# Query packs by selecting matmuls in two layers of a four-block attention kernel, and an earlier store of one attention result

## The chip, the cores and the metric

One NeuronCore of a Trainium2 chip runs the whole program. The metric is the device time of one execution in microseconds (us), lower is better. Engines: TensorE (PE, matmuls; PEld is its weight load), VectorE (DVE), ScalarE (ACT), GpSimd (POOL), SyncE (SP, here only a queue that issues DMAs), and 16 DMA engines that they share.

## What is computed

Four blocks run one after the other on x [2 x 256 x 128] and a context [2 x 512 x 128], all float32. Batch is 2. Each block is built from multi-head attention:

```python
def attention(q_in, kv_in):                 # 16 heads of 8 (CA1: 8 heads of 16)
    q, k, v = heads(q_in @ Wq + bq), heads(kv_in @ Wk + bk), heads(kv_in @ Wv + bv)
    return softmax(q @ k.T * scale + bias) @ v
x = L0(x, ctx)      # SA0 with distance bias, CA0, gated feed forward
x = L1(x, ctx, p)   # CA1, then a recurrence s = silu(s @ A.T) + u_t over 256 tokens, then + mod
x = L2(ctx, x)      # SA2 (mask after the softmax), CA2, relu feed forward
x = L3(x, ctx, m)   # CA3 with a key mask, RMS norms
```

So there are six attention layers, SA0, CA0, CA1, SA2, CA2, CA3, numbered 0 to 5. SA0 and SA2 attend over 256 keys, the others over 512. Layer norms stand between them. In L2 the heads are merged without moving the head axis back, so that the attention's result has to be put in another order (a store to DRAM and a load, "zstore" and "zload").

## The kernel before, in words

**Units.** A unit is one layer for one batch: unit u = 2 * layer + batch. Units 8 and 9 are CA2 for batch 0 and 1 (the change calls unit 8 CA2.0), units 10 and 11 are CA3, units 6 and 7 are SA2. A unit's heads are worked in groups of four. Unit 8 has the groups 28 to 31, unit 9 the groups 32 to 35, unit 10 the groups 36 to 39, unit 11 the groups 40 to 43.

**Query packs.** Float32 products are formed from bfloat16 parts: a query is split into three parts (`qp`, 128 x 3 x 256, written by `qproj` L1387 and `qsplit` L1395 to L1402 on DVE), and six terms (`TERMS`, with part numbers `Q_TERM`) make the 48 rows per head of `q_pack` [128 partitions x 16 heads x 256 tokens]. The move from `qp`, whose partitions are (dimension, head), to `q_pack`, whose partitions are (dimension, term), is made by six DMAs of 64 KB from SP (`qload`, L738), one for each term. Keys are packed in the same way by `kload` (L777). A unit's first score matmul waits for all six (`q_landed`).

**One group.** `scores` (PE L842) writes score tiles of 128 queries x 512 keys into one of three PSUM banks (`ring`); DVE reduces each tile to its row maxima (L1278, `rowmax`), eight tiles for a group of a layer with 512 keys. DVE then splits the negated maxima into two bfloat16 values (`shift_p`, L1286 and L1288), and PE transposes them (`shift`). For the first group of most units ("direct") the transposes (L855) are copied by ACT straight into rows 96 and 97 of `q_pack` (L1122); for the others ACT copies them to `shift_t` (L1127) and a DMA puts them there. A `step` (PE L878, four matmuls into `st_ps`) forms the scores again, transposed and shifted, for 128 keys; ACT takes the exponential (L1111, `probs_e`), and `values` (L915) multiplies by the values. `drain` (L1117), `finish` (PE L967, DVE L1297 and L1300) divide by the sums. In SA2 a `triangle` on POOL (L1530) masks each `probs_e`, and `values` waits for it (L911).

**The ring.** Many small stages (projections, transposes, feed forward) pass through the same three banks in one fixed order: PE may fill a bank only when the bank's last reader has freed it.

**What sets the order.** A planner, `schedule()`, runs when the program is built. It keeps a list of items with what each needs (`needs()`), a cost for each part on its engine (`parts()`), and small preferences (`FIRST`). It puts out the item with the lowest due time next; every engine and the SP queue then executes its share of the items in just this order (`SCHED`). `chain(u)` lists what follows a unit's last group up to the query of unit u + 2. For unit 6: zstore, zload, zadd (L1318), norm, a transpose, then `qproj`, `qsplit`, `qload` of unit 8. For unit 8: the same, then the feed forward, two norms with `tokd` (DVE L1366 and L1368) between them, and the query of unit 10. POOL has `pow` (L1497), `tok`, and two steps of each key split (L1514, L1520) beside the triangles.

**Fillers.** `dense(n)` issues n matmuls of 128 x 512 into a `st_ps` bank that nobody reads (L930). It stands after each score tile of the first group of units 4, 5, 8 and 10 (`BETWEEN`, one matmul), after the `shift` of those groups (three matmuls), and while the query packs of units 8 and 10 are written (`WHILE_WRITTEN`: 6 and 10 matmuls for unit 8, 24 for unit 10).

**The recurrence.** `scan` runs 254 dependent small matmuls and Silus between PE and ACT. DVE and POOL do little in it; POOL clears buffers.

**SP's order** around unit 8 is: query pack of unit 8, `kload` of unit 11 (seven DMAs), the store of unit 7's result (L797), later its load (L803).

## Time and profile before

| what | us |
|---|---|
| three runs before | 621.99, 627.26, 707.47 |
| their median | 627.26 |
| the profiled execution, its own time | 627.03 |
| its span (first to last instruction) | 625.2 |
| PE busy in the span | 549.7 |
| DVE busy | 308.9 |
| ACT busy | 266.4 |
| POOL busy | 123.8 |

The profile is of one execution. Its rows count from the start of the span. "Busy" of PE includes matmuls at either clock, so it is not the same as useful speed. Some 1.8 us of the time lie outside the span. The recurrence fills roughly the stretch from 247 to 384 us; layers SA0 to CA1 lie ahead of it, SA2 to CA3 behind it.

### The profile page before, as it was taken

What the parts mean: (1) busy time and instruction counts of PE and PEld (TensorE: products, weight loads), DVE (VectorE), ACT (ScalarE), POOL (GpSimd) and SP (SyncE); (2) the same over time, 40 slices, a digit from 0 to 9 for tenths busy, and PEclk for the clock granted to TensorE, in tenths of its full rate; (3) what the DMA queues carried; (4) which work ended last, traced back from release to release, by engine and by line L of the source; (5) the groups of instructions that cost most, each with busy time, mean ns of one, the idle gap of its engine ahead of it and who ended that gap; (6) DMA issues with size and microseconds to landing.
All of it is one profiled execution on the core that took longest, in us unless ns stands there. A gap on an engine that the chain in (4) does not pass through costs nothing.

```text
span 625.2 us, 10448 instructions
## 1 busy us (share of the span) xinstructions
PE 549.7 (88%) x3946; PEld 287.8 (46%) x3946; DVE 308.9 (49%) x810; ACT 266.4 (43%) x578; POOL 123.8 (20%) x123
## 2 busy tenths in 40 slices
PE   4899888999988788999999999878888899799884
PEld 3665543346455243555555555544433334244332
DVE  4846488876267532000000000667577894577772
ACT  1246545564433353333333332255615557046553
POOL 9314500011020105910000000035711002010000
PEclk9999998999888988999999998679998999979997
DMA  5711310000220110000000000230140010200000
GB/s 152 290 52 41 79 53 25 2 2 2 77 51 0 43 35 0 2 1 0 1 2 1 0 1 0 78 79 3 18 86 22 15 19 1 43 1 21 7 11 10
DMA packets 41473, 20.78 MB, mean 33 GB/s; under 512 B 19462, under 2 KB 40511, under 8 KB 41280
## 3 DMA queue, kind: packets, MB, share of 16 engines
q1 hardware_dynamic: 38550, 15.42, 10.2%
q10 hardware_dynamic: 2872, 4.68, 2.1%
q8 instruction: 32, 0.52, 0.4%
q14 instruction: 19, 0.16, 0.1%
HBM read 6.54 MB, written 0.79 MB: 12 GB/s over the span
## 4 chain that ended last, share of the span: by engine, by line
PE 56%; DVE 22%; issue 6%; DMA 6%; ACT 5%; SPq 3%; POOL 1%; DVEq 0%; ACTq 0%; POOLq 0%
PE st_ps L923 13%; DVE rowmax L1278 13%; PE st_ps L942 8%; PE st_ps L878 6%; PE o_ps L915 5%; PE ring L842 5%; PE ring L1007 2%; PE ring L819 2%; SPq L738 2%; ACT probs_e L1111 2%; PE ring L1018 2%; DMA z_scratch<-attn 2%; DMA q_pack<-qp 2%; DVE shift_p L1286 1%; PE ring L967 1%
## 5 line engine op out<-in xcount | busy, mean ns | idle before, releaser
L1278 DVE TENSOR_REDUCE rowmax<-ring 128x1 f32<-128x512 f32 (+1 forms) x288 | 183.5, 683 | 37.0 <-PE ring L842 27.4
L1111 ACT ACTIVATE probs_e<-st_ps 128x1024 f32<-128x1024 f32 x144 | 144.7, 1024 | 93.9 <-PE st_ps L878 78.0
L923 PE MATMUL st_ps<-dist_sb,idb_sb 128*128 128x512 bf16 x268 | 104.4, 397 | 0.0
L1224 ACT ACTIVATE w_sb<-st_ps 64x2 f32<-64x2 f32 x255 | 42.1, 165 | 92.2 <-PE st_ps L942 92.1
L842 PE MATMUL ring<-k_odd,q_pack 96*128 96x256 bf16 (+1 forms) x224 | 64.0, 341 | 14.6 <-issue 4.8
L942 PEld LDWEIGHTS st_ps<-w_sb 64*64 64x64 f32 x508 | 47.7, 131 | 59.2 <-ACT w_sb L1224 59.2
L942 PE MATMUL st_ps<-w_sb 64*64 64x2 f32 x508 | 69.4, 204 | 0.4 <-ACT w_sb L1224 0.4
L1458 DVE TENSOR_TENSOR w_sb<-w_sb 64x512 f32<-64x512 f32 x1 | 0.7, 682 | 135.5 <-ACT w_sb L1224 135.5
L1497 POOL TENSOR_TENSOR rs<-ve,half 128x2 f32<-128x2 f32 x20 | 14.1, 704 | 263.7 <-DVE ve L1349 199.5
L878 PE MATMUL st_ps<-q_pack,k_odd 128*128 128x256 bf16 x320 | 54.8, 285 | 3.0 <-ACT probs_e L1111 2.2
L842 PE MATMUL ring<-k_even,q_pack 96*128 96x512 bf16 x128 | 46.4, 389 | 5.6 <-DVE rowmax L1278 3.6
L1514 POOL TENSOR_TENSOR kf<-kf,kp 128x512 f32<-128x512 f32 x8 | 9.3, 1158 | 176.4 <-ACT kf L1159 176.2
L842 PEld LDWEIGHTS ring<-k_odd,q_pack 96*128 96x128 bf16 x224 | 21.3, 103 | 46.0 <-DVE rowmax L1278 21.2
L915 PE MATMUL o_ps<-probs_e,v_even 128*16 128x256 f32 x512 | 41.6, 402 | 0.3
L878 PEld LDWEIGHTS st_ps<-q_pack,k_odd 128*128 128x128 bf16 x320 | 29.7, 101 | 24.9 <-issue 9.0
L1297 DVE RECIPROCAL rden<-ring 128x8 f32<-128x8 f32 x44 | 8.9, 203 | 61.9 <-PE ring L967 61.8
L878 PE MATMUL st_ps<-q_pack,k_even 128*128 128x256 bf16 x256 | 38.7, 277 | 0.5 <-ACT probs_e L1111 0.5
L878 PEld LDWEIGHTS st_ps<-q_pack,k_even 128*128 128x128 bf16 x256 | 22.1, 98 | 20.3 <-issue 11.0
L915 PE MATMUL o_ps<-probs_e,v_odd 128*16 128x256 f32 (+1 forms) x384 | 28.9, 385 | 0.6
L923 PEld LDWEIGHTS st_ps<-dist_sb,idb_sb 128*128 128x128 bf16 x268 | 26.0, 97 | 6.3 <-issue 2.0
L1122 ACT ACTIVATE q_pack<-ring 2x1024 bf16<-2x1024 bf16 x9 | 9.1, 1011 | 42.4 <-PE ring L855 42.4
L930 PE MATMUL st_ps<-dist_sb,idb_sb 128*128 128x512 bf16 x84 | 26.2, 402 | 0.0
(188 smaller groups left out, 662.3 us busy)
## 6 DMA issues: line engine op xcount, KB each, us to landing
q_pack<-qp SPq DMA_DIRECT2D x72, 64.0 KB, 2.0
k_even<-kp SPq DMA_DIRECT2D x24, 128.0 KB
k_odd<-kp SPq DMA_DIRECT2D x24, 128.0 KB, 2.4
w_sb<-in_w ACTq DMA_DIRECT2D x1, 2048.0 KB
k_odd<-kp SPq DMA_DIRECT2D x18, 64.0 KB
tok_sb<-in_toks ACTq DMA_DIRECT2D x1, 832.0 KB, 7.2
q_pack<-shift_t SPq DMA_DIRECT2D x35, 4.0 KB
ctxT_sb<-in_ctx_t SPq DMA_DIRECT2D x1, 512.0 KB, 6.3
```

The lines of the kernel that those rows point to most:

```text
L738: sp.dma_start(q_term(u, n)[:, 0:HEADS[layer] * T].rearrange("p (h t) -> p h t", t=T), qp[b][:, Q_TERM[n], :]).then_inc(q_landed[u], 16)
L819: pe.matmul(dst[:, i * 128:(i + 1) * 128], ones_row[:, :], row_sb[:, ROW[name], :], start=(i == 0), stop=False, skip_group_check=True)
L842: last = nc.tensor.matmul(to, q_rows(u, 0, rows_n)[:, h * T + qt * 128:h * T + (qt + 1) * 128], k_rows(u, 0, rows_n)[:, h * n_keys:(h + 1) ...
L878: last = nc.tensor.matmul(to, k_rows(u, 0, rows_n)[:, h * n_keys + kt * 128:h * n_keys + (kt + 1) * 128], q_rows(u, 0, rows_n)[:, h * T:(h ...
L915: last = nc.tensor.matmul(o_ps[32 * j:32 * j + wide, 0:T], v[:, kt, heads_of(gi)[j], :], e[:, j * T:(j + 1) * T], start=(kt == 0), stop=(k ...
L923: nc.tensor.matmul(st_ps[1][:, 0:512], idb_sb[:, :], dist_sb[:, :, :].rearrange("p t k -> p (t k)"), start=True, stop=True)
L930: nc.tensor.matmul(st_ps[steps % 2][:, 0:512], idb_sb[:, :], dist_sb[:, :, :].rearrange("p t k -> p (t k)"), start=True, stop=True)
L942: nc.tensor.matmul(scan_ps[:, (t - 1) * B:t * B], W("at", S_STATE), G[:, t - 1, :], start=False, stop=(t == T - 1), skip_group_check=True) ...
L1111: nc.scalar.activation(probs_e[n % 3][:, :], st_ps[n % 2][:, :], ACT.Exp, scale=exp_scale(STEPS[n][0])).then_inc(exp_done, 1)
L1224: nc.scalar.activation(G[:, t, :], scan_ps[:, (t - 1) * B:t * B], ACT.Silu).then_inc(scan_g, 1)
L1278: nc.vector.tensor_reduce(rowmax[gi % 2][:, qt, j0:j0 + n], src[:, :].rearrange("p (h k) -> p h k", h=n), AX_X, ALU.max)\
L1497: nc.gpsimd.tensor_tensor(rs[b][:, :], ve[b][:, :], half[:, 0:QT], ALU.pow).then_inc(chain_s[b], 1)
```

## The change

1. The query packs of units 8 and 10 (`PACKED`) are no longer loaded by DMA. A matrix `pick` of zeros and ones is set up by POOL during the recurrence, over weights that are no longer needed. For each pair of heads, six matmuls (three parts, two heads; 128 x 48 weights, 256 columns) select the rows into a ring bank, and ACT copies 48 x 512 values from there into `q_pack`. There are eight such `pack` items for a unit. The scores of group g need pack 2g + 1. Packs 3 to 7 are put behind score tiles 0 to 4 of the unit's first group.
2. `qproj` of unit 8 is put behind the last `values` of unit 7 (`values` 79).
3. Unit 11's `kload` is put behind unit 7's `zload`.
4. Unit 8's `tokd` is put ahead of the `finish` of group 34; step 64 (SA2's first) is put ahead of tile 0 of group 22.
5. Of the fillers, those after a `shift` go (three matmuls for each of units 4, 5, 8 and 10), those of unit 8 go from 16 to 6, those of unit 10 from 24 to 8. The ones between score tiles stay.
6. ACT executes one small Exp right behind the recurrence's last Silu.

```diff
-WHILE_WRITTEN = {(8, 0): 6, (8, 1): 10, (10, 0): 24}
+WHILE_WRITTEN = {(8, 0): 6, (10, 0): 8}
+PACKED = (8, 10)
...
-    query = [("qproj", nxt), ("qsplit", nxt), ("qload", nxt)]
+    query = [("qproj", nxt), ("qsplit", nxt), *([("pack", nxt, i) for i in range(8)] if nxt in PACKED else [("qload", nxt)])]
...
+        "pack": [("PE", 0.65), ("ACT", 0.55)],
...
-            line([("scores", gi, i)], ("qload", u), ("kload", u), *([("scores", gi, i - 1)] if i else [("scores", gi - 1, len(tiles(gi - 1)) - 1)] if gi else []))
+            line([("scores", gi, i)], ("pack", u, 2 * g + 1) if u in PACKED else ("qload", u), ("kload", u), *([("scores", gi, i - 1)] if i else [("scores", gi - 1, len(tiles(gi - 1)) - 1)] if gi else []))
...
+    line([("tokd", 8, "b"), ("finish", GROUP_AT[(9, 2)])])
+    line([("step", 64), ("scores", 22, 0)])
...
-    line([("qproj", 8), ("dense", 8, 0), ("dense", 8, 1), ("scores", GROUP_AT[(8, 0)], 0)])
-    line([("dense", 8, 1)], ("finish", last_group(7)))
-    line([("qproj", 10), ("dense", 10, 0), ("scores", GROUP_AT[(10, 0)], 0)], ("finish", last_group(9)))
+    line([("qproj", 8), ("dense", 8, 0), ("pack", 8, 0)], last_values(7))
+    line([("qproj", 10), ("dense", 10, 0), ("pack", 10, 0)], ("finish", last_group(9)))
+    line([("zload", 7), ("kload", 11)])
+    for u in PACKED:
+        for i in range(3, 8):
+            line([("pack", u, i)], ("scores", GROUP_AT[(u, 0)], i - 3))
...
@@ PE, in the loop over SCHED
+                elif kind == "pack":
+
+                    u, i = item[1], item[2]
+                    layer, b = UNITS[u]
+                    if i == 0:
+                        pe.wait_ge(picks_set, TERMS)
+                    dst = claim(pe, item)
+                    for part in range(PARTS):
+                        if i == 0:
+                            pe.wait_ge(q_parts[b], PARTS * layer + part + 1)
+                        for j in range(2):
+                            last = nc.tensor.matmul(dst[0:TERMS * 8, j * T:(j + 1) * T], pick[:, part, 2 * i + j, :, :].rearrange("p d n -> p (d n)"), qp[b][:, part, :],
+                                                    start=(part == 0 and j == 0), stop=(part == PARTS - 1), skip_group_check=True)
+                    last.then_inc(full(item), 1)
                 elif kind == "shift":
                     shift(item[1])
-                    if GROUPS[item[1]][1] == 0 and GROUPS[item[1]][0] in BETWEEN:
-                        dense(3, STEPS_AHEAD[item])
@@ ACT
+                elif kind == "pack":
+                    u, i = item[1], item[2]
+                    src = filled(act, item)
+                    nc.scalar.activation(q_rows(u, 0, TERMS * 8)[:, 2 * i * T:2 * (i + 1) * T], src[0:TERMS * 8, :], ACT.Copy).then_inc(free(item), 1)
...
+                    nc.scalar.activation(table[:, :], half_b[:, 0:1], ACT.Exp)
@@ POOL, at the end of the scan's item
+                    taken(pool, ("uproj", 4))
+                    taken(pool, ("uproj", 5))
+                    own(nc.gpsimd.memset(w_sb[:, pick_at:pick_at + PARTS * 16 * 8 * TERMS // 2], 0.0))
+                    for n in range(TERMS):
+                        nc.gpsimd.tensor_copy(pick[:, Q_TERM[n], :, :, n], idb_sb[:, :].rearrange("p (d h) -> p h d", h=16)).then_inc(picks_set, 1)
+                    pool.wait_ge(picks_set, TERMS)
```

## Rows read from the trace of the kernel before

**Rows 1.** Stretches: us, busy us of PE, PEld, DVE, ACT, POOL; PEclk; DMA share; GB/s.

```profile
240.00:380.00 140.00, 138.30 (x768) 72.65 (x766) 3.05 (x9) 43.82 (x253) 26.67 (x17) 0.99 0.00 1
...
480.00:516.00 36.00, 32.19 (x260) 13.20 (x258) 32.28 (x70) 20.80 (x28) 0.00 (x0) 1.00 0.11 20
```

**Rows 2.** Chain that ended last, from 438 us: start, us, what.

```profile
438.25 5.32 DMA z_scratch<-attn
...
463.54 6.47 DMA z_scratch<-attn
...
470.02 2.12 DMA z<-z_scratch
```

**Rows 3.** Timeline around unit 8's start: start, us, engine, line, out<-in, count [idle before].

```profile
452.76 0.70 PE L1007 MATMUL ring<-XT,w_sb 128*128 128x256 f32 x2 [0.44 <-ACT XT L1136]
...
453.36 1.16 POOL L1520 TENSOR_TENSOR kp<-kf,kp 128x512 bf16<-128x512 f32 x1
...
454.60 1.47 POOL L1530 TENSOR_TENSOR probs_m<-probs_e,tri_sb 128x512 f32<-128x512 f32 x1
...
456.26 0.42 DVE L1402 TENSOR_TENSOR qp<-qr,qp 128x256 bf16<-128x256 f32 x1
...
458.36 3.89 SPq L777 DMA_DIRECT2D k_odd<-kp  x6
...
459.88 0.39 PE L842 MATMUL ring<-k_even,q_pack 96*128 96x512 bf16 x1 [0.18 <-DMA q_pack<-qp]
...
460.31 4.87 DVE L1278 TENSOR_REDUCE rowmax<-ring 128x1 f32<-128x512 f32 x8 [2.20 <-PE ring L842]
...
472.23 0.42 DVE L1318 TENSOR_TENSOR r<-z,X 128x256 f32<-128x256 f32 x1 [2.83 <-DMA z<-z_scratch]
```

**Rows 4.** Timeline at 467 us; one line's instructions (ns min/median/max).

```profile
467.84 1.04 PE L878 MATMUL st_ps<-q_pack,k_even 128*128 128x256 bf16 x8
...
L1158 ACT ACTIVATE kp<-ring x2: 592/594/597, 402.9 to 444.6; 128x512 bf16<-128x512 f32 x2
```

**Rows 5.** Stretches of 3 us, columns as in rows 1.

```profile
471.00:474.00 3.00, 1.17 (x13) 0.42 (x11) 1.77 (x4) 1.36 (x2) 0.00 (x0) 1.00 0.17 49
...
474.00:477.00 3.00, 2.41 (x27) 1.05 (x19) 2.73 (x11) 0.37 (x1) 0.71 (x1) 0.66 0.00 0
...
546.00:549.00 3.00, 1.85 (x11) 1.09 (x12) 2.76 (x8) 0.41 (x1) 0.47 (x1) 0.60 0.01 3
```

**Rows 6.** Timeline around unit 10's start.

```profile
526.62 0.60 DVE L1359 TENSOR_SCALAR nrm<-r,mv,rs 128x128 f32<-128x128 f32 x2 [0.89 <-POOL rs L1497]
...
528.91 0.41 DVE L1366 TENSOR_TENSOR r<-nrm,tok_sb 128x256 f32<-128x256 f32 x1
...
533.33 0.70 PE L1007 MATMUL ring<-XT,w_sb 128*128 128x256 f32 x2 [0.56 <-ACT XT L1136]
...
535.74 0.43 DVE L1402 TENSOR_TENSOR qp<-qr,qp 128x256 bf16<-128x256 f32 x1
...
538.65 0.46 SPq L803 DMA_DIRECT2D z<-z_scratch  x1
...
540.37 0.39 PE L842 MATMUL ring<-k_odd,q_pack 96*128 96x512 bf16 x1 [1.17 <-DMA q_pack<-qp]
...
542.60 0.42 DVE L1318 TENSOR_TENSOR r<-z,X 128x256 f32<-128x256 f32 x1
```

**Rows 7.** Chain that ended last, at units 4, 5 and 10.

```profile
181.06 1.05 PE st_ps L930 x3
...
220.03 1.39 PE st_ps L930 x3
...
548.55 1.39 PE st_ps L930 x3
```

**Rows 8.** Timeline of ACT at SA2's first exponential.

```profile
409.46 1.28 ACT L1111 ACT_TABLE_LOAD   x1
...
410.99 1.94 ACT L1111 ACTIVATE probs_e<-st_ps 128x1024 f32<-128x1024 f32 x2 [0.25 <-PE st_ps L878]
```

More of the change, by code:

```diff
@@ L334 @@
 IN_RING = {"scores", "shift", "finish", "attnT", "oproj", "nT", "qproj", "kproj", "vproj", "glu", "ffout", "relu",
-           "win", "uproj", "ssm", "xT", "cT", "mod1", "mod2", "flag"}
-FIRST = {"inputs": 3.0, "step": 0.03, "values": -0.6, "shift": 1.24, "finish": 0.5, "drain": 0.5, "triangle": -0.6, "scores": 0.0}
+           "win", "uproj", "ssm", "xT", "cT", "mod1", "mod2", "flag", "pack"}
+FIRST = {"inputs": 3.0, "step": 0.03, "values": -0.6, "shift": 1.24, "finish": 0.5, "drain": 0.5, "triangle": -0.6, "scores": 0.0, "pack": 0.0}
 CHAIN_FIRST, EXTRA_FIRST = 0.51, -0.45
@@ L367, in schedule @@
                 if not (kind == "step" and x[0] in ("step", "values")) and not (kind in ("values", "scores") and x[0] == "drain") \
-                        and not (kind == "values" and x[0] == "values") and not (kind == "scores" and x[0] == "scores") and not (kind == "shift" and x[0] == "shift"):
+                        and not (kind == "values" and x[0] == "values") and not (kind == "scores" and x[0] == "scores") and not (kind == "shift" and x[0] == "shift") and not (kind == "pack" and x[0] == "pack"):
                     t = max(t, done[x] - (1.3 if kind == "ffout" and x[0] == "glu" else 0.0))
@@ L433 @@
         _uses[_k] += 1
-STEPS_AHEAD = {item: sum(i[0] == "step" for i in SCHED[:n]) for n, item in enumerate(SCHED) if item[0] in ("scores", "dense", "shift")}
+STEPS_AHEAD = {item: sum(i[0] == "step" for i in SCHED[:n]) for n, item in enumerate(SCHED) if item[0] in ("scores", "dense")}
 IN_CHAIN = {"stats", "pow", "norm", "tokd", "zadd", "outmul"}
@@ L531, in build_program @@
         q_scale = sb("q_scale", [128, 1])
+        table = sb("table", [128, 1])
         half_b = sb("half_b", [128, 4])
@@ L571, in build_program @@
         chain_s = [sem(f"chain{b}") for b in range(B)]
+        pick_at = W_COLS["w3"][0]
+        pick = w_sb[:, pick_at:pick_at + PARTS * 16 * 8 * TERMS // 2].bitcast(BF16).rearrange("p (a h d n) -> p a h d n", a=PARTS, h=16, n=TERMS)
+        picks_set = sem("picks_set")
         q_parts = [sem(f"q_parts{b}") for b in range(B)]
@@ L832, in scores @@
                 rows_n, n_keys = TERM_ROWS, KEYS[layer]
+                if i == 0 and u in PACKED:
+                    taken(pe, ("pack", u, 2 * g + 1))
                 if g == 0 and i == 0:
-                    pe.wait_ge(q_landed[u], 16 * (TERMS + (layer == SA2)))
+                    if u not in PACKED:
+                        pe.wait_ge(q_landed[u], 16 * (TERMS + (layer == SA2)))
                     pe.wait_ge(k_landed[u], landings(u))
@@ L1380, in _ @@
                     dve.wait_ge(in_first, 64)
-                    if u >= 2:
+                    if u - 2 in PACKED:
+                        taken(dve, ("pack", u - 2, 7))
+                    elif u >= 2:
                         dve.wait_ge(q_landed[u - 2], 16 * (TERMS + (UNITS[u - 2][0] == SA2)))
```

## The prediction, written before the changed kernel ran

> **What bounds the kernel now.** I read the table by stretches first. In the recurrence (240 to 380 us) PE is busy nearly throughout and POOL for 26.67 of 140 us, so what POOL gains there is free up to some 110 us. Behind it no engine rules alone: from 480 to 516 us PE is busy for 32.19 and DVE for 32.28 of 36 us [rows 1]. Work that is added to either shows there, and only waits in front of both can be won. So I looked next at the chain of waits for such places. It runs through the store and load of unit 7's result, 6.47 and 2.12 us; unit 6's store took 5.32 [rows 2]. Then I read the timeline where units 8 and 10 get their queries: DVE stands 2.83 us for unit 7's load [rows 3], and in front of unit 10 PE waits for a query DMA until 540.37 [rows 6]. The scores of units 8 and 10 can't begin before their packs are there. The sum below is made against the profiled execution, 627.03 us (span 625.2, 1.8 outside); the median of the runs shown, 627.26, is practically the same, though they spread from 621.99 up.
>
> **Cost of one pack.** Eight matmuls of 256 columns took 1.04 us, 0.13 each [rows 4]; six take 0.78. The lower bound is half of a 512-column matmul: three of those took 1.39 us when the clock was at half [rows 7], so 0.23 each at full and 0.12 for half the columns, 0.7 for six. I take 0.7. ACT's copy of 128 x 512 float32 from a ring bank into bfloat16 took 0.59 [rows 4]; 48 partitions instead of 128 may make it no cheaper. Sixteen packs are 11 us of PE and 9.5 us of ACT, of which ACT's share is beside its idle time (it has no exponentials to do at either start).
>
> **Start of unit 8, later.** Before, qproj starts at 452.76, POOL's triangle for values 79 runs from 454.60 to 456.07 behind a key split at 453.36, the third query part is written by 456.68, and the first score tile follows at 459.88 [rows 3]. Now qproj stands behind values 79. Nothing in the diff gives that triangle an earlier place on POOL, so I take qproj to start when values 79 has its mask and last matmuls, 456.3, which is 3.5 us later. Were the triangle moved ahead of tok and the key split, it would be under 1. From qproj to the third part took 2.8 us at unit 10 (533.33 to 536.17) [rows 6]; 3.9 at unit 8, where a cast ran beside POOL. With 0.5 for finish 27 in between on DVE the third part is there at 459.6. Pack 0 ends with its last two matmuls 0.3 later, then come two ACT copies of 0.59 with a hop each: the first score tile at 461.4, 1.5 later than 459.88. The six fillers lie in the wait for the third part and cost nothing; without that cover they would cost 1.4.
>
> **Group 28, slower.** Packs 3 to 7 stand between score tiles 0 to 5. A tile (0.23), its filler (0.23) and a pack (0.7) are 1.15 us of PE, against 0.6 of DVE for a tile (eight in 4.87) [rows 3]. Five times the difference is 2.7 us. Group 28's maxima are then ready 4.2 us later, and its first step too.
>
> **Unit 7's result, earlier.** SP issues the store behind seven DMAs of unit 11's keys, from 458.36 for about 4.5 us [rows 3]. With these behind the zload, the store goes out as soon as finish 27 is written, about 458.5; with unit 6's 5.3 us and the load's 2.1 it is there at 466.4, when DVE is in group 28. The wait of 2.83 us at 472.23 goes [rows 3], and so does part of what follows it: PE was busy for only 1.17 of 3 us from 471 to 474, and in the next 3 us its granted clock was 0.66, so part of them at the half level, 1.2 GHz [rows 5]. What is late next is DVE itself: 4.2 us lost at the start, 2.8 us won at the wait, about 1 us won in clock and PE idle time. I take the stretch of units 8 and 9 as 0.4 slower. Its bounds are 3 faster (early triangle, clock kept) and 4 slower (nothing of PE's lost time is made up). Unit 11's keys land 5 us later, but that unit is the last of all. On SP the next items behind them are the shift of group 29 and qload 9, due well after the seven DMAs have been issued at about 468.
>
> **Start of unit 10.** tokd of unit 8 starts at 528.91 though its norm ended at 527.22; DVE had finish 34 ahead of it [rows 6]. It can go 1.6 us earlier, but qproj 10 remains behind finish 35 on PE, so I count 0.8 of that: qproj at 532.5, third part at 535.4. The eight fillers end before that (the 24 reached 539). Pack 0 and 1 and their copies bring the first tile to 537.1 instead of 540.37, 3.3 earlier [rows 6]. But zadd 9 needs a load that SP issued at 538.65 and that takes 2.1 us, so it is there at 540.8 whatever the packs do. DVE passes zadd at 540.8 rather than 542.60 [rows 6]: 1.8 us are kept, and the packs' pace lies beside this wait. If that load were no limit it would be 3.3; if the five packs' 2.7 us all showed, 0.6.
>
> **Fillers behind a shift.** At unit 10 they stand on the chain with 1.39 us, at unit 5 with 1.39, at unit 4 with 1.05 [rows 7]. Behind them in PE's queue wait score tiles and the first step (unit 10), glu (unit 4) and win (unit 5). At unit 8 ACT's copy covers them. I count 1.4 at unit 10 and, of 2.4 at units 4 and 5, 1.8, since a later shift DMA and ACT take up some. Lower bound 0, or below if the clock suffers. Unit 9's chain up to qproj 11 queues on PE and DVE behind the same steps, so unit 11 starts as much earlier as unit 10's first step.
>
> **SA2's first exponential** runs at 410.99, just behind a table load that ended at 410.74 and 0.25 behind the step's matmuls [rows 8]. Moving the step ahead of one tile (two matmuls, at half clock 0.6 on the chain) and the load ahead by 20 us gives 0.6; either alone would give less, as the other would end last. Bounds 0 and 0.9.
>
> The Trainium skill, "ScalarE: Activation LUTs", section "What ACT_TABLE_LOAD costs", puts a switch at about 1.28 us for the load and 1.38 for a drain. The trace shows a load of 1.28 and no idle time of that size around it; an estimate by the page would win 1.4 us more, 620.0 in all.
>
> **POOL's picks.** A memset of 128 x 1152 and six small copies, 5 to 10 us, in a stage where POOL has over 100 us free. Nothing. If they ran behind the scan they would delay pack 0 by that much.
>
> **The sum.** Units 4 and 5 1.8, SA2 0.6, units 8 and 9 -0.4, unit 10's start 1.8 and fillers 1.4, less 0.2 for ACT copies that meet exponentials: 5.0. 627.03 - 5.0 = 622.0 us. Seen against a measurement that can tell about 2% (12.5 us), that is no change.
>
> **Rivals.**
> A: the gains add up. DVE takes up unit 7's result with no loss at the start since the triangle comes early (3.4 more than forecast) and the clock stays up through unit 10's first steps, where it now is 0.60 from 546 to 549 (2 us more) [rows 5]. 616.6. For it: the packs keep PE busy where it waited for a DMA. Against: nothing in the diff moves the triangle.
> B, the other side: the clock falls in the pack phase. PE now waits about 2 us for a triangle, runs for 1, waits for the third part and for two copies, all in front of unit 8, with ten fillers fewer. A fall followed just such a thin stretch (1.17 of 3 us, then 0.66) [rows 5]. At the half level a tile, filler and pack cost 2.3 us instead of 1.15; five are 5.8 us more for a unit, and 3 more in the lead-in. At unit 8 alone 622.0 + 8.0 = 630.0. It decides from about four slow pairs on. Against: the packs are themselves activity of PE, and that fall came where PE had no filler between its waits.
> The Trainium skill speaks for B ("TensorE: Matmul & The Clock Gate", section "HAM oscillation — how this bites in real kernels"): waits between groups of matmuls bring the throttle back, group after group. By that rule the removed fillers are a loss at units 4 and 5 too. The trace agrees so far: 1.17 busy of 3 us, then 0.66 of full speed.
> C: the packs win nothing. Group 36 loses on pace what its start wins, and later in-order queues give back the fillers: only SA2 and units 4 and 5 count, 627.03 - 2.4 + 1.4 for unit 8's late start = 626.0. For it: PE and DVE are both about 90% busy behind the start.
>
> **How the numbers follow.** Forecast 0.5 (619 to 625), A 0.15, B 0.15, C 0.2. The time is the forecast's, 622.0. The range reaches to A's 616 and most of B, 630. Over 2% faster means under 614.7, beyond A: 0.07. Over 2% slower means above 639.6, B at both units and more: 0.03. Within: 0.9.
>
> **What would show it.** After: no L738 DMAs at 454 and 534; qproj 8 at about 456, first tile of unit 8 at 460.5 to 462 (in this trace's time, less what was won ahead), tiles of group 28 about 1.1 us apart, zadd 7 without a wait; first tile of unit 10 about 3 us earlier and zadd 9 waiting on its load; clock 1.00 in the pack phases. It is wrong if pack matmuls show 0.2 us each or more, if qproj 8 comes before triangle 79, or if qproj 11 has not moved by 2 to 4 us against group 36.

## The result, and the profile after

The changed kernel took 630.2 us (median of 20 runs, 623.9 to 714.14) and the kernel before 622.63 (20 runs, 618.56 to 707.47). The ratio is 1.0087, with a 95% interval of 1.006 to 1.0115. In a second set, with 12 runs of the changed kernel (median 625.49) beside 32 of the kernel before (625.57), it was 1.0025 (0.9988 to 1.0061). So it is a little slower, by 0.9% in the first set and by no more than the noise in the second; 622.0 was forecast.

The profiled execution on record took 714.14 us because its whole recurrence ran with PE's clock at half; such executions, which the kernel before has too, are left out of the ratios (not of the medians), so the rows below are from another profile of the same kernel (629.13 us, span 627.3), and where an experiment's profile has such a recurrence, only what lies behind it is read.

Absolute times move by 5 to 6 us with clock falls ahead of the recurrence, which differ between executions of one kernel. So I count from the end of the recurrence (DVE's 64 x 512 add of the state, at 383.08 us in the trace before, at 382.26 after). By that count unit 8's first row maximum comes at 77.23 us before and 77.57 after, and the end at 242.15 and 245.07: 2.9 us are lost there. This start repeats less well than what follows it: in the profile on record, of the same changed kernel, it is 78.96.

Timeline of the changed kernel around unit 8's start (start, us, engine, line, out<-in, count, [idle before <- releaser]), which answers to [rows 3]:

```profile
453.99 0.41 PE L926 MATMUL o_ps<-probs_m,v_self 128*16 128x128 f32 x8 [0.58 <-POOL probs_m L1565]
...
454.33 0.70 PE L1034 MATMUL ring<-XT,w_sb 128*128 128x256 f32 x2
...
457.18 0.43 DVE L1437 TENSOR_TENSOR qp<-qr,qp 128x256 bf16<-128x256 f32 x1
...
457.20 2.17 PE L980 MATMUL ring<-qp,w_sb 128*48 128x256 bf16 x16 [0.16 <-DVE qp L1435]
...
458.10 1.90 ACT L1240 ACTIVATE q_pack<-ring 48x512 bf16<-48x512 f32 x3 [3.24 <-PE ring L980]
...
459.40 0.39 PE L857 MATMUL ring<-k_even,q_pack 96*128 96x512 bf16 x1
...
459.82 4.28 DVE L1311 TENSOR_REDUCE rowmax<-ring 128x1 f32<-128x512 f32 x7 [2.22 <-PE ring L857]
...
463.56 1.49 PE L980 MATMUL ring<-qp,w_sb 128*48 128x256 bf16 x12
464.02 0.41 DVE L1351 TENSOR_TENSOR r<-z,X 128x256 f32<-128x256 f32 x1
...
466.30 1.49 PE L980 MATMUL ring<-qp,w_sb 128*48 128x256 bf16 x12
...
468.15 0.69 DVE L1311 TENSOR_REDUCE rowmax<-ring 128x1 f32<-128x512 f32 x1 [0.23 <-PE ring L857]
...
469.13 0.83 PE L980 MATMUL ring<-qp,w_sb 128*48 128x256 bf16 x6
...
470.77 0.69 DVE L1311 TENSOR_REDUCE rowmax<-ring 128x1 f32<-128x512 f32 x1 [1.93 <-PE ring L857]
```

qproj 8 stands behind values 79, as forecast, and runs at 454.33; from the third query part (457.18) to the first tile it is 2.2 us. But packs 3 to 7 do not stand between tiles 0 to 5. PE issues all eight tiles of group 28 one behind the other, and DVE reduces seven of them at 0.61 us each, then does zadd 7 and the eighth. On PE four packs follow (twelve matmuls at 463.56, twelve at 466.30) with group 28's shift between them. Only then comes group 29's first tile, which DVE reduces at 468.15. Pack 7 stands ahead of the second (six matmuls at 469.13), which DVE reaches at 470.77, after it stood 1.93 us. zadd 7 at 464.02 waits for nothing: the 2.83 us of [rows 3] are gone.

The changed kernel's chain that ended last (start, us, what), against [rows 2], with one row at unit 8 and two at unit 10:

```profile
440.91 2.52 DMA z<-z_scratch
...
466.37 1.42 PE ring L980 x12
...
535.44 5.20 DMA z_scratch<-attn
540.65 2.12 DMA z<-z_scratch
```

Unit 7's store and load have left the chain. In their place stand packs, and at unit 10 the store and load of unit 9, which end at 542.77.

Stretches of the changed kernel, columns as in [rows 1], against [rows 5]:

```profile
477.00:480.00 3.00, 1.79 (x9) 0.60 (x8) 2.68 (x9) 0.55 (x2) 0.00 (x0) 1.00 0.10 27
480.00:483.00 3.00, 2.79 (x10) 1.36 (x11) 2.87 (x5) 0.37 (x1) 0.00 (x0) 0.58 0.00 1
```

The clock still falls once behind unit 8's start, after a stretch in which PE was busy for 1.79 of 3 us. Timeline at unit 10, against [rows 6]:

```profile
535.22 0.70 PE L1034 MATMUL ring<-XT,w_sb 128*128 128x256 f32 x2 [0.56 <-ACT XT L1163]
...
539.86 0.39 PE L857 MATMUL ring<-k_odd,q_pack 96*128 96x512 bf16 x1
...
542.86 0.42 DVE L1351 TENSOR_TENSOR r<-z,X 128x256 f32<-128x256 f32 x1
```

From qproj 10 to the first tile it is now 4.6 us, where it was 7.0, and zadd 9 comes 0.1 behind its load, as forecast.

### The profile page after: what moved, and what is told of

It reads as the page before. It is cut to its first block, busy times and chain, and to the rows that moved or that the text cites. A ratio compares the mean times of both kernels' runs of the same rounds, so it can differ in the third digit from the quotient of the medians.

```text
span 712.3 us, 10585 instructions
## 1 busy us (share of the span) xinstructions
PE 635.3 (89%) x4004; PEld 320.2 (45%) x4004; DVE 306.1 (43%) x810; ACT 277.2 (39%) x595; POOL 127.1 (18%) x130
## 4 chain that ended last, share of the span: by engine, by line
PE 64%; DVE 22%; issue 5%; ACT 4%; DMA 2%; POOL 1%; SPq 1%; DVEq 0%; POOLq 0%; ACTq 0%
PE st_ps L938 19%; DVE rowmax L1311 13%; PE st_ps L957 11%; PE st_ps L893 7%; PE o_ps L930 6%; PE ring L857 5%; PE ring L831 2%; PE ring L1034 2%; PE ring L1045 2%; ACT probs_e L1138 1%; PE ring L980 1%; PE ring L994 1%; DMA q_pack<-qp 1%; DVE shift_p L1319 1%; SPq L750 1%
## 5 line engine op out<-in xcount | busy, mean ns | idle before, releaser
L938 PE MATMUL st_ps<-dist_sb,idb_sb 128*128 128x512 bf16 x268 | 157.6, 594 | 0.0
L957 PEld LDWEIGHTS st_ps<-w_sb 64*64 64x64 f32 x508 | 72.3, 202 | 111.0 <-ACT w_sb L1255 111.0
L957 PE MATMUL st_ps<-w_sb 64*64 64x2 f32 x508 | 93.9, 253 | 0.4 <-ACT w_sb L1255 0.4
L893 PE MATMUL st_ps<-q_pack,k_odd 128*128 128x256 bf16 x320 | 56.8, 291 | 1.5 <-ACT probs_e L1138 1.0
L893 PE MATMUL st_ps<-q_pack,k_even 128*128 128x256 bf16 x256 | 40.5, 285 | 0.0
L994 PE MATMUL ring<-id_sb,o_sb 128*128 128x128 f32 x88 | 18.1, 287 | 9.0 <-ACT o_sb L1144 8.2
L857 PEld LDWEIGHTS ring<-k_even,q_pack 96*128 96x128 bf16 x128 | 11.6, 98 | 29.0 <-DVE rowmax L1311 15.0
```

Of the source, the lines that this page charges most:

```text
L857: last = nc.tensor.matmul(to, q_rows(u, 0, rows_n)[:, h * T + qt * 128:h * T + (qt + 1) * 128], k_rows(u, 0, rows_n)[:, h * n_keys:(h + 1) ...
L893: last = nc.tensor.matmul(to, k_rows(u, 0, rows_n)[:, h * n_keys + kt * 128:h * n_keys + (kt + 1) * 128], q_rows(u, 0, rows_n)[:, h * T:(h ...
L938: nc.tensor.matmul(st_ps[1][:, 0:512], idb_sb[:, :], dist_sb[:, :, :].rearrange("p t k -> p (t k)"), start=True, stop=True)
L957: nc.tensor.matmul(scan_ps[:, (t - 1) * B:t * B], W("at", S_STATE), G[:, t - 1, :], start=False, stop=(t == T - 1), skip_group_check=True) ...
L994: last = nc.tensor.transpose(dst[:, qt * 128:(qt + 1) * 128], o_sb[gi % 2][:, qt * 128:(qt + 1) * 128], id_sb[:, :])
```

## The experiments

Where the times of a kernel are given, the ratio is to the kernel before, run on the same chip, in five rounds. The other columns are times between points of one trace of each kernel, worked out from the starts of DVE's row maxima and add and of ACT's exponentials. (1) is from the recurrence's end to unit 8's first maximum; the other columns count from that maximum: (2) the first maximum of group 29, (3) the first exponential of group 29, (4) group 35's first exponential, near unit 9's end, (5) unit 10's first maximum, (6) the last instruction.

```
                                  (1)    (2)    (3)    (4)    (5)    (6)    ratio
before                           77.23   5.37  19.28  65.17  80.49 164.93
changed                          77.57   8.32  22.80  66.71  80.46 167.51  1.0025
changed, fillers restored        78.01   9.07  23.55  67.73  81.48 168.92  1.0061
changed, qproj 8 early           74.92  10.65  23.82  68.35  82.10 168.95  1.0018
before, no fillers behind shifts 77.41   5.37  18.65  64.55  80.01 163.59  0.9997
changed without packs            76.61   5.37  17.67  63.17  78.28 160.92  0.9937
packs for unit 8 alone           77.69   8.32  22.80  66.66  83.17 168.16  1.0055
packs for unit 10 alone          76.84   5.37  17.67  63.17  74.61 159.41  0.9933
changed, packs held among tiles  76.85  12.19  22.38  66.36  80.10 175.71  1.0174
order of packs 8, none issued    82.75   9.54  24.23  68.14  84.63 167.84  1.0165
packs 8 by hand, among tiles     76.25   8.91  21.21  66.71  81.60 164.52  1.0035
packs 8 by hand, late            76.56   6.14  20.36  66.73  82.75 166.56  1.0119
before, key load behind z load   79.52   5.37  17.68  63.18  78.63 160.82  1.0015
packs 8, qproj 8 early           74.41  10.65  23.20  67.27  84.52 167.43  1.0022
the same order, none issued      77.84  12.08  25.45  70.20  86.80 169.94  1.0080
packs 10 by hand                 78.38   5.37  17.66  63.15  75.14 162.02  0.9906
```

Columns (2) to (4) repeat to 0.02 us where the order and the clock are the same (63.17, 63.18, 63.17, 63.15), which is why they carry more than the ratios, whose intervals are 0.3% to 0.6% to either side. Columns (1) and (6) are weaker. (1) was 77.57 and 78.96 in two profiles of the changed kernel. Behind column (5), kernels whose order is the same there took 82.19 (key load moved) to 84.99 (packs for unit 8 alone).

**The changed kernel again, and its fillers.** First the changed kernel as it is:

> The changed kernel once more, for a profile in which the recurrence keeps the full clock. Theory F (the fillers behind the shifts were not dead weight: without them the clock stays at half longer after units 5 and 10 start) and theory P (the packs and the late query of unit 8 cost more than they win) both expect 625 to 631 us, 3 to 8 more than the kernel before. F expects the half-clock stretch at unit 5's start to be 6.8 us or more instead of 3.4; P expects the stretch from the recurrence's end to the end of the program to be 2 to 5 us longer.

1.0025 (0.9988 to 1.0061). Then with the three fillers behind a shift put back:

```diff
...
                     shift(item[1])
+                    if GROUPS[item[1]][1] == 0 and GROUPS[item[1]][0] in BETWEEN:
+                        dense(3, STEPS_AHEAD[item])
```

> The changed kernel with the three fillers behind each of the four shifts put back, all else as changed. F expects at least half of the loss back: 3 us or more faster than the changed kernel, with the recurrence rarely or never at the half clock. P expects 0 to 2 us slower than the changed kernel, since the fillers are 3.9 us of matmuls of which some stand on the chain.

1.0061 (1.0024 to 1.0098), and 1.4 us more from unit 8's first maximum to the end. The counterpart is the kernel before with these two lines taken away:

> The kernel before with only the fillers behind the four shifts taken out. F expects 1 to 5 us slower than the kernel before, and now and then a recurrence at half clock. P, and my recorded prediction, expect it 1 to 3 us faster.

0.9997 (0.996 to 1.0034), where my forecast had 1 to 3 us, and 1.3 us less to the end. The theory that the missing fillers cost clock behind the recurrence fell in both: there they were dead weight. Its other part, that the recurrence itself would run at half more often, is taken up in the last section.

**qproj 8 at its old place**, in the changed kernel:

```diff
-    line([("qproj", 8), ("dense", 8, 0), ("pack", 8, 0)], last_values(7))
+    line([("qproj", 8), ("dense", 8, 0), ("pack", 8, 0)])
```

> The changed kernel with unit 8's query projection no longer held behind the last values of unit 7. P expects 1.5 to 3.5 us faster than the changed kernel: the first tile of unit 8 comes that much earlier, against the end of the recurrence. F expects no difference beyond noise from this edit.

1.0018 (0.9983 to 1.0052). The first maximum is 2.65 earlier (74.92 for 77.57), but at the end only 1.2 is left, less than the 1.5 to 3.5 that theory P wanted.

**One half of the packs, none, or both.** For these PACKED is (), (8,) or (10,), and each unit without packs gets its query load, order lines and fillers of before:

```diff
-PACKED = (8, 10)
+PACKED = ()
```

> The changed kernel without its packs: units 8 and 10 get their queries by DMA again, with qproj 8, the fillers and the order of before; the unit 11 keys behind zload 7, SA2's step and table load, tokd of unit 8, the missing fillers behind the shifts and the picks' setup on POOL stay as changed. Theory W (the packs' work on PE and the late query lose more than the rest wins): 2 to 4 us faster than the kernel before, some 621 to 623, and 3 us or more faster than the changed kernel; zadd 7 about 6 us earlier against the recurrence's end than before. Theory N (the packs cost nothing, the other edits lose what they win): the same as the changed kernel within 1 us.

> Packs for unit 8 alone, unit 10's query by DMA with its 24 fillers. Theory W: between the changed kernel and the one without packs; the step from group 28's maxima to group 29's stays at about 8.5 us and the one from group 36's to group 37's goes back to 6.5; if the harm is unit 8's (a first step later than before, with three steps in its way), this one is as slow as the changed kernel. If it is unit 10's alone, as fast as the kernel without packs. Theory N: same as the changed kernel.

> Packs for unit 10 alone, unit 8's query by DMA and its qproj where it was. The counterpart of the run with packs for unit 8 alone: under theory W the gap from group 36's maxima to group 37's is 12 us and the one of groups 28 and 29 goes back to 5.4. Whatever the first lacks of the changed kernel's loss should show here.

Without packs 0.9937 (0.9898 to 0.9976), with unit 8's 1.0055 (1.0013 to 1.0097), with unit 10's 0.9933 (0.989 to 0.9975). From the recurrence's end to the last instruction these are 237.52, 245.85 and 236.25 us, the kernel before 242.15: the other edits win 4.6, unit 8's packs lose 8.3, unit 10's win 1.3 (one trace each; the ratios tell unit 8's loss from noise, not unit 10's gain). Theory N fell. The gap between the first maxima of groups 28 and 29 opened as theory W had it (8.32 with unit 8's packs, 5.37 without). That of groups 36 and 37 went from 6.51 to 8.32 with unit 10's packs alone, where W wanted 12; there it costs less than the early query wins. With both packs, in the changed kernel, it is 12.10.

Not all of the 8.3 belongs to the packs. In the profile with unit 8's packs unit 11 gets its query late:

```profile
570.99 4.33 SPq L750 DMA_DIRECT2D q_pack<-qp  x6
...
578.80 0.82 PE L857 MATMUL ring<-k_odd,q_pack 96*128 96x512 bf16 x3 [2.19 <-DMA q_pack<-qp]
```

From the issue of the last of these six DMAs to the tile it took 4.09 us. In the eleven other profiles in which unit 11's first tile waits for this DMA it took 2.24 to 2.49, three of them with unit 8's packs (2.24 by hand, 2.30 by hand late, 2.25 with qproj 8 early). The one with qproj 8 early has the same order from unit 9 on. So about 1.7 us belong to a DMA that landed late in this one execution (why is not known), and 6.6 are left.

**Packs held among the tiles**, as the forecast had them:

```diff
             line([("pack", u, i)], ("scores", GROUP_AT[(u, 0)], i - 3))
+            line([("scores", GROUP_AT[(u, 0)], i - 2)], ("pack", u, i))
```

> The changed kernel with its packs 3 to 7 held between the first group's score tiles (tile i-2 behind pack i), as the forecast took them to be, and not in front of group 29's and group 37's tiles. Theory G (the place of the packs: DVE stands idle between the two first groups): the gaps between the maxima of groups 28 and 29, and 36 and 37, shrink to about 6 us, and the kernel is 2 us or more faster than the changed one. Theory L (the packs' load on PE, wherever they stand): the gap moves into the first group, whose maxima are that much later, and the time is the same within 1 us.

1.0174 (1.0113 to 1.0236), worse than either theory had it. By column 4 it is 0.35 faster than the changed kernel, at unit 8 then as theory L had it: the tiles are slower and nothing is won. At unit 10 the planner, which now had holes between the tiles, filled them with unit 9's norm and feed-forward block. Timeline there:

```profile
535.11 0.83 PE L981 MATMUL ring<-qp,w_sb 128*48 128x256 bf16 x6
...
539.22 0.44 PE L838 MATMUL ring<-id_sb,nrm 128*128 128x128 f32 x2 [3.27 <-DVE nrm L1393]
...
541.46 1.47 PE L981 MATMUL ring<-qp,w_sb 128*48 128x256 bf16 x6
...
545.27 0.42 DVE L1346 TENSOR_TENSOR r<-ring,X 128x256 f32<-128x256 f32 x1 [4.67 <-PE ring L1073]
```

PE stands 3.27 us for the norm with the tiles of group 36 queued behind it, its clock falls (six pack matmuls take 1.47 us, 0.83 ahead of it), and DVE stands 4.67. As a whole the run does not decide between G and L, but it showed that what a constraint on packs does to other items can be the larger effect. That is theory O of the next runs.

**Order or work.** The planner's order for unit 8's packs kept, but the packs dropped from it and the query loaded by DMA:

```diff
 SCHED = schedule()
+SCHED = [("qload", 8) if i == ("pack", 8, 0) else i for i in SCHED if i[0] != "pack" or i == ("pack", 8, 0)]
+PACKED = ()
```

> The kernel with packs for unit 8 alone, its order of all engines kept exactly, qproj 8 behind the last values included, but the packs themselves are not issued: the query comes by DMA again. Theory O (the loss is the order that the planner makes once it has packs to place: unit 7's norm and steps 80 to 84 move against group 29's tiles): as slow as with packs for unit 8, some 7 us slower than without packs. Theory K (it is the packs' work itself, 6 us of PE and 5 of ACT, and the wait for their banks): back to within 3 us of the kernel without packs, of which 1 to 2 are the late query.

1.0165 (1.0128 to 1.0202). Without the packs' work the time from the first maximum to the end is 167.84, with it 168.16. But the first maximum came 5 us later (82.75) and the clock fell about it, so this did not separate the two. The reverse: the order of the kernel without packs, with unit 8's packs put into it by hand (0 to 2 ahead of tile 0, 3 to 7 behind tiles 0 to 4):

```diff
 SCHED = schedule()
+PLACE = {(28, 0): (0, 1, 2), (28, 1): (3,), (28, 2): (4,), (28, 3): (5,), (28, 4): (6,), (28, 5): (7,)}
+_s, SCHED = SCHED, []
+for _i in _s:
+    if _i[0] == "scores" and _i[1:] in PLACE:
+        SCHED += [("pack", 8, k) for k in PLACE[_i[1:]]]
+    if _i not in (("qload", 8), ("dense", 8, 1)):
+        SCHED.append(_i)
+PACKED = (8,)
```

> The order of the kernel without packs, written down as it is, with unit 8's packs put into it by hand: 0 to 2 ahead of the first tile, 3 to 7 behind tiles 0 to 4; ten fillers less. Theory O: within 2 us of the kernel without packs, thus 6 us faster than with the planner's order. Theory K: the same 7 us slower as with packs for unit 8 in the planner's order.

1.0035 (0.9994 to 1.0077). From its timeline, one of five equal periods:

```profile
454.88 0.84 PE L989 MATMUL ring<-qp,w_sb 128*48 128x256 bf16 x6
...
455.65 0.39 PE L866 MATMUL ring<-k_even,q_pack 96*128 96x512 bf16 x1
...
455.75 0.59 ACT L1249 ACTIVATE q_pack<-ring 48x512 bf16<-48x512 f32 x1 [0.71 <-PE ring L989]
455.88 0.38 PE L954 MATMUL st_ps<-dist_sb,idb_sb 128*128 128x512 bf16 x1
...
456.08 0.69 DVE L1320 TENSOR_REDUCE rowmax<-ring 128x1 f32<-128x512 f32 x1 [0.61 <-PE ring L866]
456.19 0.84 PE L989 MATMUL ring<-qp,w_sb 128*48 128x256 bf16 x6
```

A pack, a tile and a filler take 1.31 us (454.88 to 456.19), and DVE, whose own pace is 0.61, stands 0.61 in each. Five times 0.70 is 3.5, and 3.54 is what it is behind the kernel without packs, at group 29's first maximum (8.91 against 5.37) and still 3.6 at the end. So the work costs 3.5 in the old order. The planner's order has 3.6 more at the end (168.16 against 164.52), but none of it by column 4 (66.66 against 66.71). Of the 3.6, 1.6 come between columns 4 and 5, where the planner orders unit 9's end and unit 8's norms differently. The other 2.1 lie behind column 5, where the two orders are the same: 1.7 are the late DMA above, and the clock fell for 6.8 us there and for 3.4 here. The packs thus cost 3.5 by their work and some 1.6 by the order, less than theory O had for the order and less than theory K had for the work. The ratios (1.0055 and 1.0035) do not separate the two kernels, and this profile, 619.78 us, is the shortest of the kernel's 12 executions. The same by hand with each pack only ahead of the group that reads it (packs 0 and 1 in front, the others within groups 28 to 30):

> The same hand-written order, but each pack only as early as the group that reads it: packs 0 and 1 ahead of group 28, 2 and 3 within it, 4 and 5 within group 29, 6 and 7 within group 30. Theory O: as the run before or 1 us better, perhaps a little faster than the kernel without packs. Theory K: still 4 us or more slower than without packs, as PE does the same work; only the gap between groups 28 and 29 is gone.

1.0119 (1.0079 to 1.0159). The gap is gone (6.14), but by column 4 it stands at 66.73, no different from 66.71. The packs' work shows wherever it stands, as theory K had it; its ratio, 1.0119, is worse than the trace would give, from three executions.

**The key load behind the z load**, alone in the kernel before:

```diff
+    line([("zload", 7), ("kload", 11)])
     line([("qproj", 8), ("dense", 8, 0), ("dense", 8, 1), ("scores", GROUP_AT[(8, 0)], 0)])
```

> The kernel before with one line more: unit 11's keys behind the load of unit 7's result. The kernel without packs was 0.6% faster than before; if that gain is this edit's, 2 to 3 us faster than before here, with zadd 7 about 6 us earlier; if it is SA2's step and table and the rest, within 1 us of before.

1.0015 (0.9967 to 1.0062), so its times show nothing; its first maximum came 2.3 us late, with a clock fall at 410.4 in front. From there on it is 2.0 us ahead of before by column 4 and 1.9 by column 5, like the kernel without packs (63.18 and 63.17). At the end it is 4.1 ahead, but from column 5 on its order is that of the kernel before, and that one's clock fell for 6.8 us behind unit 10's start, where this one's did not. 2.0 is the edit's; the rest may be the execution's.

**The same question with the query early.** Packs for unit 8 alone with qproj 8 at its old place, then its order with no pack issued, and last unit 10's packs by hand:

> Packs for unit 8 alone, with qproj 8 at its old place ahead of the last values, and the planner's order for that. Theory O: its order still loses, 4 to 7 us slower than without packs from unit 8's first tile to the end (160.9 us there). Theory K: 3.5 us, the five times 0.7 us that PE's pack, tile and filler take longer than DVE's maximum.

> The same order without the packs' work, query by DMA at its old place, so that the first tile comes as without packs. Theory O: the loss from unit 8's first tile to the end stays within 1.5 us of the run with the packs' work. Theory K: it goes, within 1 us of the kernel without packs (160.9 us).

> Packs for unit 10 alone, put by hand into the order of the kernel without packs: 0 to 3 ahead of the first tile, 4 and 5 behind tiles 0 and 1, 6 and 7 within group 37, and zadd 9 behind tile 4. If the planner's order gives back what the early query wins (theory O): 2 us or more faster than without packs, the fastest kernel of the study, about 0.990 of before. If PE's load gives it back (theory K): as fast as with the planner's order, within 1 us.

1.0022 (0.9994 to 1.005), 1.008 (1.0034 to 1.0126) and 0.9906 (0.986 to 0.9952, 617.89 us). Taking the packs' work out of the planner's order brought nothing back: 169.94 to the end against 167.43. Part of that 2.5 us is clock, granted at 0.72 from 533 to 545 us, and it is more than the 1.5 that theory O allowed. Timeline of the kernel that has the order and no packs:

```profile
546.01 0.61 PE L872 MATMUL ring<-idb_sb,shift_p 128*2 128x128 bf16 x8 [1.85 <-DVE shift_p L1323]
546.66 1.01 ACT L1151 ACTIVATE q_pack<-ring 2x1024 bf16<-2x1024 bf16 x1 [5.01 <-PE ring L872]
...
547.73 1.15 PE L895 MATMUL st_ps<-q_pack,k_even 128*128 128x256 bf16 x8 [1.10 <-ACT q_pack L1151]
...
548.67 1.49 PE L859 MATMUL ring<-k_even,q_pack 96*128 96x512 bf16 x3
549.34 1.89 DVE L1313 TENSOR_REDUCE rowmax<-ring 128x1 f32<-128x512 f32 x3 [3.47 <-PE ring L859]
```

Group 28's shift and first steps stand in PE's queue ahead of group 29's first tile. The steps wait for ACT's 1.01 us copy of the shift, and DVE, which has the tiles to do meanwhile, stands 3.47 us. In the kernel without packs the same stretch reads:

```profile
459.52 1.28 DVE L1312 TENSOR_REDUCE rowmax<-ring 128x1 f32<-128x512 f32 x2
459.75 0.61 PE L871 MATMUL ring<-idb_sb,shift_p 128*2 128x128 bf16 x8 [0.88 <-DVE shift_p L1322]
...
460.40 1.01 ACT L1150 ACTIVATE q_pack<-ring 2x1024 bf16<-2x1024 bf16 x1 [9.21 <-PE ring L871]
...
461.05 1.28 DVE L1312 TENSOR_REDUCE rowmax<-ring 128x1 f32<-128x512 f32 x2
...
461.69 1.04 PE L894 MATMUL st_ps<-q_pack,k_even 128*128 128x256 bf16 x8
```

Here two tiles of group 29 stand ahead of the shift and more ahead of the steps, and DVE reduces them while ACT copies. So an order alone can cost what the packs' work costs and more: without the work, column 4 is 7.0 us behind the kernel without packs here (70.20) and 5.0 in the first such run (68.14), both with the clock at half about the first tile. The two do not add up, as with the packs in place column 4 is 66.66 in one planner's order, 67.27 in the other and 66.71 by hand. What shows of the planner's order beside the work is what comes between columns 4 and 5: 16.51 us with packs for unit 8 alone and 17.25 with qproj 8 early, against 15.11 without packs and 14.89 by hand.

Unit 10's packs by hand made the fastest kernel, 0.9906 where the planner's order gave 0.9933 and no packs 0.9937, but these intervals overlap. Its trace, with a clock fall just in group 36, ends later (162.02), so whether the hand order is better than the planner's stays open.

## Why the prediction failed

622.0 was forecast, 5.0 us faster; it came 0.9% slower in one set and 0.25% in the other. The median, 630.2, is 0.2 above the 630 to which the range reached, and it is on the wrong side of no change.

**The step that failed: unit 8's packs.** "Packs 3 to 7 stand between score tiles 0 to 5", at 2.7 us, with 1.5 for the late query, made 4.2 for the packs of unit 8. They lose 8.3 in the traces, 6.6 without the late DMA. The parts, unit 8's packs against none:

- The first tile comes 1.1 later (1.5 forecast).
- 3.5 more are lost by column 4 (2.7 forecast). They are the packs' work on PE: by hand they cost the same 3.5.
- 1.4 more are lost up to unit 10's first maximum, where the planner orders unit 9's end and unit 8's norms differently. The forecast had nothing for it.
- 2.3 more lie behind it, in an order that is the same: 1.7 of the late DMA, and the clock at half for 6.8 us against 3.4.

The forecast read one line of the diff, which says that pack i does not come before tile i-3, as if it put pack i right behind that tile. It sets only an earliest place. `schedule()`, run by itself on the changed kernel, gives PE this order behind tile 7 of group 28: packs 3 and 4, shift 28, packs 5 and 6, tile 0 of group 29, steps 80 and 81, unit 7's transpose, pack 7, step 82, tile 1 of group 29. So group 28 was not slower by 4.2: its first exponential comes 86.33 us behind the recurrence's end, 85.40 before. The loss is group 29's, whose first exponential comes at 100.37, 96.51 before. The size of the work itself was close: 1.31 a period where 1.15 was taken, 0.84 a pack where 0.7 was.

**The same step at unit 10.** With both packs in the kernel the planner puts unit 9's norm and transpose, the start of its feed forward, packs 5 to 7 and two steps ahead of group 37's first tile, and the gap between the first maxima of groups 36 and 37 is 12.10 us. With unit 10's packs alone that tile stands ahead of the steps and pack 7, and it is 8.32. From unit 10's first maximum to the end the changed kernel takes 87.05 us (86.99 in its other profile), the one with unit 10's packs alone 84.80: 2.2 us that no term of the forecast had, and that neither pack costs by itself.

**"A stretch of units 8 and 9 0.4 slower" set 4.2 against 3.8.** Against the recurrence's end group 35's first exponential comes 1.9 later than before. The wait of 2.83 us went as forecast, but of the 3.8 for unit 7's early result 2.0 show by unit 9's end in the run with this edit alone.

**The clock.** I counted about 1 us from a clock that stays up. It does stay up behind unit 8's start where the old order stands, with packs by hand or without any, and in the run with packs held among tiles. In the planner's other orders with packs it falls as before, to 0.58 behind the stretch with 1.79. The busy share of one stretch does not tell the two apart. Without packs (first row) it was 1.92 of 3 us and the next stretch was still granted 1.00; with unit 8's packs (the other two) it was 1.93 and the clock fell:

```profile
457.00:460.00 3.00, 1.92 (x11) 0.58 (x10) 2.76 (x7) 0.00 (x0) 0.00 (x0) 1.00 0.37 106
...
472.00:475.00 3.00, 1.93 (x15) 0.62 (x8) 2.68 (x9) 0.76 (x2) 0.00 (x0) 1.00 0.17 46
475.00:478.00 3.00, 2.66 (x10) 1.00 (x9) 3.00 (x6) 0.00 (x0) 0.00 (x0) 0.64 0.00 1
```

The Trainium skill ("TensorE: Matmul & The Clock Gate", section "HAM oscillation — how this bites in real kernels") says that waits between groups of matmuls bring the throttle back. The trace agrees in that the fall at 480.5 us follows a stretch of such waits, of at most 0.64 us each, though not where rival B had it. In the pack phase itself the clock was 1.00 (the pack matmuls are 0.12 us apart), and the missing fillers lost nothing.

**Unit 10's start** was near. With its packs alone, its first maximum comes 3.7 us earlier than without packs (3.3 forecast), zadd 9 waits on its load, and 1.3 us are kept at the end (1.8 forecast). The fillers behind shifts gave 1.3 behind unit 8's first maximum, near the 1.4 forecast for unit 10, in part by luck: 0.6 of it came at unit 8, where none was forecast, and 0.9 behind unit 10's first maximum. The 1.8 at units 4 and 5 do not show. The first exponential of group 16, unit 4's first, is at 179.80 us without and at 179.92 with them, in two executions without a clock fall ahead, and the recurrence ends no earlier: in the seven profiles in which it ends before 378 us, at 376.60 to 377.73 without them and at 376.68 and 376.80 with them. Why this is so was not tried.

**SA2's start.** The 0.6 forecast for SA2's first exponential, which is group 20's, do not show (27.90 us behind the recurrence's end, 27.91 before). By group 24's first exponential 1.1 are won (46.58 and 47.72). They carry on to unit 8: qproj 8 starts 2.4 us later than before where 3.5 was forecast (72.07 and 69.68). The table load now runs far ahead:

```profile
382.17 1.28 ACT L1257 ACT_TABLE_LOAD   x1
383.47 0.20 ACT L1257 ACTIVATE table<-half_b 128x1 f32<-128x1 f32 x1
```

The next instruction of ACT starts 0.02 us behind the load. By the Trainium skill, "ScalarE: Activation LUTs", section "What ACT_TABLE_LOAD costs", a drain of 1.38 us goes with each switch; this trace does not show one, and the 1.4 us by that page were not won. (Less 1.4, the forecast's 622.0 is 620.6; the prediction wrote 620.0.) POOL's picks cost nothing: memset and copies ran from 264.45 for 3.9 us, within the recurrence.

**Of the rivals** B was nearest in time to the first set, by luck: its clock did not fall in the pack phase. Its terms, 5.8 and 3, add up to 8.8 and not to 8.0, so that it stood for 630.8. C ("the packs win nothing", 626.0) was right in that packs lose more on pace than their start wins, and in its remark that PE and DVE are both near 90% busy; but it named unit 10 alone, and most is lost at unit 8. A had no part in it. The rival that was missing is the planner: that an added item changes where others stand.

The sizes add up behind the recurrence, against the kernel before: 4.6 won by the other edits, 6.6 lost and 1.3 won by the packs of units 8 and 10 each by itself, 2.2 lost by the two together at unit 10, 2.9 slower in all, as the two traces differ. They come from one trace of each kernel, and the start alone varies by 1.4 us, so the last digit of such a sum means nothing.

## What to carry to other kernels

When a planner makes the order, work out the new order before pricing an edit. A constraint of the form "not before" gives no place, and moving a bottleneck engine's inputs behind a wait can cost as much as the new work. Work on an engine that is nearly full shows wherever it stands, unless a row shows a hole for it. Unit 10 had one (PE stood 2.42 us for the query DMA in the kernel without packs). At unit 8 packs 0 to 2 had the place of ten fillers, and packs 3 to 7 found none: five times the 0.70 us by which a period of pack, tile and filler is longer than DVE's maximum. To compare edits of a few us in a kernel whose clock falls at different points in each execution, count from a common event in the traces, take one edit at a time, and compare stretches whose order is the same. Here that comparison showed that 1.7 of 8.3 us were one late DMA.

## What had not been expected of the hardware

The recurrence has PE busy throughout its stretch and yet can stay at the half clock from its first steps to its end. In the profile on record:

```profile
252.00:255.00 3.00, 2.59 (x11) 0.94 (x10) 0.06 (x1) 2.00 (x5) 2.94 (x2) 0.98 0.00 0
255.00:262.00 7.00, 7.00 (x28) 3.14 (x26) 0.00 (x0) 1.49 (x9) 6.71 (x5) 0.54 0.01 4
...
300.00:460.00 160.00, 160.00 (x573) 73.98 (x572) 0.00 (x0) 31.55 (x191) 0.00 (x0) 0.50 0.00 0
```

The other profile of the same kernel has 1.00 there:

```profile
300.00:380.00 80.00, 77.71 (x447) 42.88 (x454) 0.00 (x0) 25.16 (x152) 0.00 (x0) 1.00 0.00 1
```

These matmuls write 2 columns each and wait for ACT between pairs; "busy" in such a row is time, not work. At the half level, 1.2 GHz, one took 254 ns, at the full one 204, and from ACT's first step to the end of the recurrence it took 212.4 us in the one profile and 134.4 in the other. The packs come later and can't be its cause. The fillers behind the shifts of units 4 and 5 stand ahead of it (181 and 220 us in [rows 7]). Kernels with them and without them had executions of over 690 us, 32 of 155 with and 45 of 159 without, which is too little to tell whether they matter. What decides between the two was not found.
